# One fused product and maximum per head, in place of a wide product and a wide maximum per group of eight heads

## The edit

For each of the eight heads of a group one `tensor_tensor_reduce` multiplies 128 columns of `th` by the same columns of `s_ps`, writes them to `tw`, and writes their maximum to one column of `tm`. The separate wide maximum goes. There is one semaphore event per group, after the eighth instruction, where there were two; all that waited for `tw` waits for `tm`.

```diff
-    "dve_max": ["tw0", "tm0", "tw1", "tm1", "tw2", "tm2", "tw3", "tm3"],
+    "dve_max": ["tm0", "tm1", "tm2", "tm3"],
...
 def scores(n, p):                      # TensorE
-                    pe.wait_ge(*at(f"tw{(n - 1) % 4}", p + 1 if n else p))
+                    pe.wait_ge(*at(f"tm{(n - 1) % 4}", p + 1 if n else p))
...
 def turned(n, i, p):                   # TensorE
-                    pe.wait_ge(*at(f"ml{n}" if h else f"tw{n}", p + 1))
+                    pe.wait_ge(*at(f"ml{n}" if h else f"tm{n}", p + 1))
...
 def factors(n, p):                     # ScalarE
-                    act.wait_ge(*at(f"tw{n ^ 2}", p + 1 if n >= 2 else p))
+                    act.wait_ge(*at(f"tm{n ^ 2}", p + 1 if n >= 2 else p))
...
 def scores(n, p):                      # VectorE
                 dve.wait_ge(*at(f"su{n}", p + 1))
                 if n >= 2 or p:
                     dve.wait_ge(*at(f"tt{n ^ 2}", p + 1 if n >= 2 else p))
-                dve.tensor_tensor(tw[h][:, :, :, :].rearrange("p i j k -> p (i j k)"), th[h][:, :],
-                                  s_ps[:, :, :].rearrange("p i k -> p (i k)"), ALU.mult).then_inc(sig(f"tw{n}"), 1)
-                dve.wait_ge(*at(f"tw{n}", p + 1))
                 if n >= 2 or p:
                     dve.wait_ge(*at(f"ml{n ^ 2}", p + 1 if n >= 2 else p))
-                dve.tensor_reduce(tm[h][:, :], tw[h][:, :, :, :].rearrange("p i j k -> p (i j) k"),
-                                  AX.X, ALU.max).then_inc(sig(f"tm{n}"), 1)
+                for i in range(2):
+                    for j in range(4):
+                        f = 4 * i + j
+                        ins = dve.tensor_tensor_reduce(tw[h][:, i, j, :], th[h][:, f * P:(f + 1) * P], s_ps[:, i, j * P:(j + 1) * P],
+                                                       1.0, LOWEST, ALU.mult, ALU.max, tm[h][:, f:f + 1])
+                ins.then_inc(sig(f"tm{n}"), 1)
```

More of the change, by code:

```diff
@@ L36 @@
 LN2 = float(np.log(2.0))
+LOWEST = -3e38
 CHAINS = {
@@ L709, in first_product @@
                     elif n < 2:
-                        pe.wait_ge(*at("tw3", NP))
+                        pe.wait_ge(*at("tm3", NP))
                     else:
```

## The computation

```python
scores = jnp.einsum('bhqd,bhkd->bhqk', qh, kh)
norm_q = jnp.linalg.norm(qh, axis=-1)
norm_k = jnp.linalg.norm(kh, axis=-1)
D_udps = (norm_q[..., :, None] + norm_k[..., None, :]) ** 2
D_safe = jnp.where(D_udps == 0.0, jnp.inf, D_udps)
scores = alpha * 4.0 * scores / D_safe
attn = jax.nn.softmax(scores, axis=-1)
out = jnp.einsum('bhqk,bhkd->bhqd', attn, vh)
```

## Baseline

| | |
|---|---|
| median of 3 executions | 940.39 us (939.2 to 940.7) |
| span of the profiled execution | 940.3 us |
| TensorE (PE) busy | 877.6 us, 93% |
| VectorE (DVE) busy | 692.3 us, 74% |
| ScalarE (ACT) busy | 598.2 us, 64% |
| GpSimd (POOL) busy | 448.9 us, 48% |
| 200 to 400 us: PE, DVE, ACT busy | 195.1, 173.1, 161.1 us |
| 620 to 940 us (experts): PE, DVE, ACT busy | 305.5, 196.8, 163.8 us |
| PE line 437 waiting for DVE line 1105, 100 to 500 us | 5.7 us in 13 waits |
| PE line 490 waiting for DVE line 1126, whole span | 0.6 us |

### Profiler output for the unedited kernel

The page is one execution under the profiler, slowest core; times in us unless marked ns, Lnnn a source line. Parts: engine busy times, 40 slices in busy tenths (PEclk is TensorE's granted clock), DMA queues, the critical chain, the costliest instruction groups (busy, mean ns, idle before and its releaser), DMA issues.

```text
span 940.3 us, 29163 instructions
## 1 busy us (share of the span) xinstructions
PE 877.6 (93%) x10189; PEld 762.0 (81%) x10189; DVE 692.3 (74%) x1670; ACT 598.2 (64%) x1205; POOL 448.9 (48%) x509
## 2 busy tenths in 40 slices
PE   4899999999999999999888899899999999999993
PEld 2678877787777877778666798799999999999993
DVE  6577888888888888888876677766666666666662
ACT  2478888887888877878665546355555555555551
POOL 6354756759667586675564332523222322232222
PEclk9799999999999999999989899899999999999997
DMA  5022213233222453243343773433332333233211
GB/s 152 23 75 92 92 58 99 75 92 121 75 87 88 136 166 116 74 150 113 121 136 123 288 218 50 116 65 53 49 53 48 54 49 52 48 54 49 46 24 23
DMA packets 61885, 84.72 MB, mean 90 GB/s; under 512 B 9872, under 2 KB 55312, under 8 KB 59568
## 3 DMA queue, kind: packets, MB, share of 16 engines
q1 hardware_dynamic: 47504, 64.26, 21.7%
q0 software_dynamic: 13296, 18.00, 11.2%
q10 hardware_dynamic: 944, 0.60, 0.2%
HBM read 49.86 MB, written 31.92 MB: 87 GB/s over the span
## 4 chain that ended last, share of the span: by engine, by line
PE 73%; DVE 13%; issue 7%; ACT 2%; POOL 2%; DMA 1%; SPq 0%; DVEq 0%; ACTq 0%; POOLq 0%
PE s_ps L718 10%; PE u_ps L718 10%; PE pv_ps L738 9%; PE gen L738 9%; PE s_ps L490 5%; PE gen L500 4%; PE pv_ps L525 3%; PE gen L550 2%; PE u_ps L478 2%; PE gen L463 2%; PE gen L564 2%; PE gen L687 2%; PE gen L508 2%; DVE tw L1126 2%; DVE n L1085 1%
## 5 line engine op out<-in xcount | busy, mean ns | idle before, releaser
L1579 POOL DMA_INDIRECT out<-yw,rb x71 | 110.5, 1556 | 265.5 <-DVE yw L1390 235.9
L955 ACT ACTIVATE h<-s_ps,b1t,inv 128x128 f32<-128x128 f32 x288 | 107.5, 461 | 92.5 <-PE s_ps L718 83.0
L955 ACT ACTIVATE h<-u_ps,b1t,inv 128x128 f32<-128x128 f32 x280 | 104.8, 458 | 85.6 <-PE u_ps L718 83.9
L1373 DVE TENSOR_SCALAR hs<-h,hsc 128x512 f16<-128x512 f32 x142 | 69.2, 487 | 114.9 <-ACT h L955 100.2
L848 ACT ACTIVATE pt<-gen,escale 128x512 f32<-128x512 f32 x128 | 87.2, 682 | 44.1 <-PE gen L508 34.6
L718 PE MATMUL s_ps<-xt,w1s 128*128 128x128 f16 x1728 | 106.7, 222 | 5.4 <-issue 5.4
L1375 DVE SCALAR_TENSOR_TENSOR hs<-h,hsc,hs 128x512 f16<-128x512 f32 x142 | 106.7, 751 | 5.1
L718 PEld LDWEIGHTS s_ps<-xt,w1s 128*128 x1728 | 100.5, 99 | 7.0 <-issue 6.8
L1532 POOL DMA_INDIRECT xrec<-rec,idx x64 | 72.4, 1131 | 62.2 <-DVE idx L1228 46.9
L718 PE MATMUL u_ps<-xt,w1s 128*128 128x128 f16 x1680 | 101.3, 221 | 0.0
L738 PE MATMUL pv_ps<-w2s_sb,hs 128*128 x864 | 100.9, 274 | 0.3 <-issue 0.3
(11 more groups left out here) (243 smaller groups left out, 1691.3 us busy)
## 6 DMA issues: line engine op xcount, KB each, us to landing
wl<-L_ffn_W SPq DMA_DIRECT2D x16, 1024.0 KB
rb<-xrec SPq DMA_DIRECT2D x71, 132.5 KB
w2s<-wst SPq DMA_DIRECT2D x8, 1024.0 KB
w2s_sb<-w2s SPq DMA_DIRECT2D x8, 1024.0 KB, 5.8
xin<-x SPq DMA_DIRECT2D x32, 128.0 KB, 2.1
cin<-ctx SPq DMA_DIRECT2D x32, 128.0 KB, 2.2
xres<-x SPq DMA_DIRECT2D x32, 128.0 KB, 2.4
out<-x SPq DMA_DIRECT2D x30, 128.0 KB, 2.3
```

What stands on the lines that cost most here:

```text
L955: ins = act.activation(h32[n % HBANKS][:, m % HB, :], hbank[n % HBANKS][:, o:o + SLOT], ACT.Gelu, scale=inv1[:, bass.ds(ex, 1)].bitcast(F3 ...
L1373: dve.tensor_scalar(hi, h, scale, None, ALU.mult).then_inc(sig("hi"), 1)
L1579: pool.indirect_dma_start(out[:, :], bass.IndirectOffsetOnAxis(ap=rb[j][:, D + NE:D + NE + 1], axis=0), yw[s % 2][:, :], None, compute_op= ...
```

## Timing with the edit

The edit hardly moved the run time (-0.33%).

The changed kernel takes 934.91 us (median of 20, 931.69 to 936.90) where the kernel before takes 938.79 us (median of 20, 933.93 to 940.70) beside it: a ratio of 0.9967 with a 95% interval of 0.9952 to 0.9981, so 3.9 us faster. The two profiled executions have spans of 932.2 and 940.3 us, 8.1 us apart; the span of before is longer than that of each of the 17 further executions that are listed with the experiments (932.2 to 939.5 us), so the traces' difference is larger than the change's.

A forecast was written before the change was run, and what follows sets the result against it. TensorE was taken to set the pace up to about 540 us; a loss of 0.55 us per pair at the later-opening gates, times 16, gave 9 us more, so 949 us, 8 in 10 between 936 and 964 us.

The forecast's parts named there:

- What bounds the kernel: Up to about 540 us TensorE sets the pace; VectorE counts only where TensorE waits, at the norms' turn and scores' gates.
- The length of a group: On VectorE, eight products take 1.9 us; handing out the maximum adds some 60 ns per head, so 2.4 us.
- That the chain before the norms keeps its length: VectorE's chain stays as long as before: a group of 2.4 us replaces the wide pair's 2.45 us.
- The 5.7 us of waits at the norms: TensorE's 13 waits at the norms' turn from 100 to 500 us; most go if the maximum comes free.
- That the late release costs: s_ps and th released 1.2 us later; TensorE loses 0.2 and 0.35 us at two gates, 9 us over 16 pairs.
- The strongest way to the other side: Maximum free, group 1.9 us, gates open about when TensorE arrives, norms' chain 0.5 us shorter: 935 us; chance of faster 0.25.

## Review

### Why the prediction was wrong

**The main cause.** The change makes the kernel 3.9 us faster (934.91 against 938.79 us) because VectorE needs 1.75 us for a group in place of 2.45 us, and because in one of the four groups of a pair, the one that VectorE finishes right before the next pair's norms, TensorE waits for what follows it. With the fused instructions in that group alone the kernel took 932.73 us against 938.32, and TensorE's wait for the norms fell from 11.0 to 8.5 us. With them in the other three groups alone it took 941.11 us. All groups' later release of their inputs, which the prediction feared, stopped TensorE almost nowhere: its wait at the scores rose from 0.6 to 1.5 us. The prediction said 949 us, slower.

**What bounds the kernel: right.** The prediction had TensorE setting the pace, with VectorE counting only at the norms' turn (where TensorE transposes the next pair's norms) and at the release of the scores' buffer. VectorE's busy time fell by 40.5 us and the kernel's by 3.9, and the runs moved mainly with those two waits. A third that it did not name, TensorE's wait for ScalarE's exponentials, was 1.5 us with the change and 2.8 us with the other three groups alone.

**The length of a group: the step that failed.** The prediction took 8 x 231 + 61 ns for the products, 1.9 us, and added "some 60 ns" per head for handing out the maximum, with no row to rest on, so 2.4 us. Measured: 1.75 us. The main part is the 60 ns: the maximum does leave by a second instruction, an accumulator read of 82 ns, but it starts together with the next head's product, and no time of its own shows. Eight times 60 ns are 0.48 of the 0.65 us. The rest is the product: it repeats every 208 ns, for 282 ns of its own, where 231 was worked out from a 292 ns product less 61 ns of overlap.

**That the chain before the norms keeps its length: wrong, by the same term.** The group became 0.7 us shorter, and the way from its start to the norms 0.3 us shorter in one pair that was read (7.32 to 7.01 us) and hardly in the pair ahead of it (8.01 to 7.98 us), because the work behind the group then waits. TensorE's wait there was 0.3 us in a pair, and that is what could be gained. The 5.7 us of waits at the norms from 100 to 500 us became 3.5, not "most of it gone".

**That the late release costs: right as a mechanism, but not at this delay.** The prediction had TensorE lose 0.2 and 0.35 us at the two gates of a pair (the points from which the next scores may overwrite the buffer), 9 us in all. The release came 0.5 us later, not 1.2. In the kernel before, TensorE arrived 0.84 and 0.97 us after it at the two gates that were read; in the changed one it still found them open, by 0.31 and 0.44 us. So the 0.2 and 0.35 us were 0. With the other three groups alone changed the kernel lost 2.8 us, but only 0.9 us of waiting came at the scores, and what costs the rest stays open. Two runs show what a longer group would have done. With one small instruction more per head, a group of 2.2 us, TensorE waited 9.3 us at the scores and the kernel took 946.34 us, which is the forecast's side and near its size. With the wide instructions and the release moved from 1.22 to 2.46 us after the start, it waited 18.0 us and the kernel took 956.29 us, 18.0 us slower than before.

**The strongest way to the other side: this is what happened.** It had the maximum free, the group in 1.9 us and an end at 935 us; it had only a quarter of the chances. That its 935 is the measured 934.91 us is in part luck: its group was 1.9 us and not 1.75, and it had most of 5.7 us of waits go where 2.2 us went. The range, 936 to 964 us, began 1.1 us above the measured median. The doubt was in one number, and the two values of it gave two separate times, 935 and 949, with little in between.

**What stays open.** With the second group alone changed the gain is 5.6 us, with all four 3.9 us, and with the other three alone there is a loss of 2.8 us. TensorE's granted clock has a part in this. Its mean is 0.9748 over 17 executions of the kernel before, 0.9756 over 20 of the changed one, 0.9768 over 6 with the second group alone and 0.9751 over 12 with the other three. The span times one less the clock, 23.6, 22.8, 21.6 and 23.4 us, is an estimate of what the clock costs if TensorE sets the time throughout. By it some 2 us of the 5.6 go with the clock, and none of the 2.8 us lost.

The traces, one execution of each, show where. The rows for 20 to 50 us, and one stretch inside it (PE, PEld, DVE, ACT and POOL busy, PEclk, DMA share, GB/s), first before:

```profile
20.00:50.00 30.00, 24.25 (x146) 18.70 (x144) 17.68 (x48) 15.24 (x28) 11.96 (x18) 0.77 0.20 64
30.00:35.00 5.00, 3.71 (x22) 2.50 (x22) 3.37 (x12) 2.64 (x5) 0.56 (x1) 0.50 0.19 55
```

After, with 50 to 100 us too:

```profile
20.00:50.00 30.00, 22.70 (x165) 17.32 (x163) 19.37 (x95) 16.55 (x30) 13.99 (x25) 0.89 0.23 72
50.00:100.00 50.00, 49.61 (x494) 40.31 (x495) 29.88 (x161) 39.39 (x63) 24.77 (x29) 0.93 0.19 55
```

With the second group alone:

```profile
20.00:50.00 30.00, 23.46 (x200) 18.22 (x198) 20.38 (x67) 18.12 (x33) 12.37 (x23) 0.89 0.24 73
```

The stretch at 0.50 is the low one of the two levels (1.2 in place of 2.4 GHz). Before it fell, from 20 to 25 us, TensorE was busy for 2.23 of 5 us at a granted clock of 1.00. From 20 to 100 us the clock costs by the same estimate 30 x 0.23 = 6.9 us before, 30 x 0.11 + 50 x 0.07 = 6.8 us after, and 30 x 0.11 = 3.3 us with the second group alone. Behind that the granted clock is 1.00 for twelve pairs, from the third of the norms' turns to the fifteenth (before, after, with the second group alone):

```profile
77.53 0.42 PE L437 MATMUL gen<-idb,ar 128*96 128x128 bf16 x4 [0.29 <-DVE ar L1105]
431.47 0.42 PE L437 MATMUL gen<-idb,ar 128*96 128x128 bf16 x4 [0.28 <-DVE ar L1105]
...
77.89 0.42 PE L438 MATMUL gen<-idb,ar 128*96 128x128 bf16 x4
429.06 0.42 PE L438 MATMUL gen<-idb,ar 128*96 128x128 bf16 x4
...
72.06 0.42 PE L438 MATMUL gen<-idb,ar 128*96 128x128 bf16 x4
424.01 0.42 PE L438 MATMUL gen<-idb,ar 128*96 128x128 bf16 x4
```

The twelve pairs take 353.9 us before, 351.2 after and 352.0 with the second group alone; with the other three alone they take 355.1 (78.56 to 433.61). So at an even clock all four groups gain 2.8 us, the second alone 2.0, and the other three lose 1.1. The lead of the second group alone over all four comes ahead of these pairs (72.06 against 77.89 us), and 3.5 us of it go with the clock; why the clock was low for a shorter time is open. Open is also what costs the 2.8 us with the other three groups: which of them, and whether by the later release or because the transposes of the first and third groups then start only behind the maximum and the product waits for GpSimd's use of the old maxima. None of these was changed by itself in those groups. And 4.9 of the 8.1 us between the traces of before and after lie behind the last of the norms' turns (475.9 us from 464.37 before, 471.0 from 461.22 after, the last pair's groups and then the experts). The granted clock of that stretch is 0.96 before and 0.97 after; with the second group alone it lasts 475.3 us. So a part of what the traces differ by is not shown to come from the fused instructions.

### What to carry to other kernels

When one instruction is replaced by several, two times change and they pull apart: when the last result is there, and when the first input is released. Find for each the engine that waits for it, and how far behind the release that engine arrives: 0.5 us of later release left open the two gates that were read, where the room was 0.84 and 0.97 us, and 1.24 us of it cost 18 us. A shorter instruction is worth only what the next wait in the chain leaves of it: 0.7 us less in a group brought the norms forward by 0.3 us at most in the pairs that were read. Where one unmeasured cost decides on which side of that room a change lands, the forecast has two likely times, and the range should reach both.

### What the runs showed of the hardware

- A fused product and maximum on VectorE is two instructions in the trace, 282 and 82 ns, and a new pair starts every 208 ns: the accumulator's read starts together with the next product, and no time of its own shows.
- A 128x1 instruction put between such pairs, with a time of 150 ns in the trace, adds 61 ns to each.
- Eight products of 128 columns out of PSUM, each with its maximum, take 1.75 us; the product alone in one instruction of 1024 columns takes 1.22 us, and with a separate maximum 2.45 us.
- Where TensorE waits for a maximum on VectorE, its first matmul starts 0.15 us after the maximum's end (324.22 and 324.37 us).
